# Attention kernel: the next unit's maxima spread over rows through DRAM, banks seeded by ScalarE at nearly all steps

## What was changed

The maxima no longer go through TensorE and a PSUM bank, except for the first unit. The sync engine's queue stores the 1,024 negated maxima (8 of 4 bytes in each partition) to a row in DRAM and loads that row back into all 128 partitions of `shift_t`. The row maxima run up to 8 steps ahead instead of 4, so that they end near step 8. All steps but the first two are seeded, apart from the second steps that follow a turned or projected output block; a seed waits for the copy out of its bank. The beside work stands ahead of the two value products of its block. Projections move from steps 0 and 6 to 0 and 2, sums from 2 to 4, the transposes of sums and outputs from 4 to 6, and GpSimd's mixing moves by some steps, with the same instructions.

```diff
+def lead(g):
+
+    return (min(g, 8) + 1) // 2 + min(max(g - 8, 0) // 8, 4)
+
+
 def maxima_in(g):
 
-    lo, hi = ((g * 3 + 1) // 2 if g < 8 else g + 4 for g in (g, g + 1))
+    lo, hi = (x + lead(x) for x in (g, g + 1))
     return range(min(UNIT + lo, STEPS), min(UNIT + hi, STEPS))
...
-    if p >= NP or s % UNIT not in (0, 6):
+    if p >= NP or s % UNIT not in (0, 2):
         return None
     what, q, n = (("k", p + 1, 0), ("k", p + 1, 1), ("q", p, 3), ("k", p + 1, 2),
-                  ("k", p + 1, 3), ("q", p + 1, 0), ("q", p + 1, 1), ("q", p + 1, 2))[s // UNIT * 2 + (s % UNIT == 6)]
+                  ("k", p + 1, 3), ("q", p + 1, 0), ("q", p + 1, 1), ("q", p + 1, 2))[s // UNIT * 2 + (s % UNIT == 2)]
...
+    if u in (NU - 2, NU - 1) and j in (0, 8, 10):
+        return JT + 3 * (u - NU + 2) + (0, 8, 10).index(j)
...
-    if _u and _j == 2:
+    if _u and _j == 4:
         _what.append(("sums", _u - 1))
     if projected_in(_g) is not None:
         _what.append(("projected", projected_in(_g)))
-    if _u and _j == 4:
+    if _u and _j == 6:
         _what += [("columns", _u - 1), ("rows", _u - 1)]
-    if _j == 12 and _u < NU - 1:
-        _what += [("shift", _u + 1)] * 2
...
     n, second = divmod(g, BLOCK)
-    return n > 0 and not (second and BESIDE[g - 1 - BLOCK])
+    return n > 0 and not (second and any(what in ("turned", "projected") for what, _ in BESIDE[g - 1 - BLOCK]))
...
+    shift_row = nc.dram_tensor("shift_dram", [2, 2 * CH], F32, kind="Internal").ap()
...
+                def spread_shift(u):
+
+                    sp.wait_ge(shift_ready, u + 1)
+                    sp.dma_start(shift_row[u % 2].rearrange("(a q) -> q a", q=P), shift[:, u % 2].rearrange("p h i -> p (h i)").bitcast(F32),
+                                 allow_slow_non_contiguous=True).then_inc(shift_out, 16)
+                    sp.wait_ge(shift_out, 16 * u)
+                    if u >= 2:
+                        sp.wait_ge(s_full, 2 * UNIT * (u - 1))
+                        sp.wait_ge(seed_in, seeds(UNIT * (u - 1) - 1))
+                    sp.dma_start(shift_t[u % 2][:].rearrange("p h q -> p (h q)").bitcast(F32), shift_row[u % 2].partition_broadcast(P)
+                                 ).then_inc(shift_in, 16)
...
+                    if j == 8 and u < NU - 1:
+                        spread_shift(u + 1)
...
-                        elif j in (4, 5, 6, 13):
-                            values(t + 1, (4, 5, 6, 13).index(j))
-                    if 7 <= j <= 12 and u:
-                        mix(u - 1, (j - 7) // 3, (j - 7) % 3)
+                        elif j < 8:
+                            values(t + 1, j - 4)
+                    if 9 <= j <= 14 and u:
+                        mix(u - 1, (j - 9) // 3, (j - 9) % 3)
...
-                    if j == 6 and u:
+                    if j == 8 and u:
...
-                def spread_shift(u, h):
-
-                    pe.wait_ge(shift_ready, u + 1)
-                    for i in range(4):
-                        ins = mm(shift_banks(u)[:, h, i * P:(i + 1) * P], shift[:, u % 2, i, h:h + 1].to_broadcast([P, P]),
-                                 ident_r[:], start=True, stop=True)
-                    if h:
-                        ins.then_inc(shift_turned, 1)
+                def spread_first_shift():
+
+                    pe.wait_ge(shift_ready, 1)
+                    for h in range(2):
+                        for i in range(4):
+                            ins = mm(mx_ps[:, h, i * P:(i + 1) * P], shift[:, 0, h, i:i + 1].to_broadcast([P, P]),
+                                     ident_r[:], start=True, stop=True)
+                    ins.then_inc(shift_turned, 1)
...
-                    if g:
-                        product(g - 2)
-                        product(g - 1)
                     for n, (what, of) in enumerate(BESIDE[g]):
                         first_read(g, n)
                         if what == "projection":
@@ -1159,12 +1171,13 @@
                             turn_sums(of)
                         elif what == "rows":
                             turn_rows(of)
-                        elif what == "shift":
-                            spread_shift(of, n)
                         elif what == "turned":
                             turn_acc(of)
                         elif what == "projected":
                             project_rows(of)
+                    if g:
+                        product(g - 2)
+                        product(g - 1)
...
-                    act.wait_ge(exp_done, 2 * g - 4 if g % BLOCK else 2 * g)
-                    act.wait_ge(shift_in, g // UNIT + 1)
-                    a(s_pair[pair_of(g)][:], shift_t[g // UNIT % 2][:].bitcast(F32), ACT.Copy).then_inc(seed_in, 1)
-
-                def shift_over(u):
-                    act.wait_ge(shift_turned, u + 1)
-                    if u >= 2:
-                        act.wait_ge(s_full, 2 * UNIT * (u - 1))
-                        act.wait_ge(seed_in, seeds(UNIT * (u - 1) - 1))
-                    a(shift_t[u % 2][:], shift_banks(u)[:], ACT.Copy).then_inc(shift_in, 1)
...
+                    if g % BLOCK:
+                        act.wait_ge(exp_done, 2 * g - 4)
+                        for what, of in BESIDE[g - 1 - BLOCK]:
+                            if what == "projection":
+                                act.wait_ge(kept, of + 1)
+                            elif what == "sums":
+                                act.wait_ge(sums_kept, of + 1)
+                            elif what == "columns":
+                                act.wait_ge(inv_known, of + 1)
+                            elif what == "rows":
+                                act.wait_ge(o_ready, of + 1)
+                    else:
+                        act.wait_ge(exp_done, 2 * g)
+                    if u == 0:
+                        act.wait_ge(shift_0_in, 1)
+                    else:
+                        act.wait_ge(shift_in, 16 * u)
+                    a(s_pair[pair_of(g)][:], shift_t[u % 2][:].bitcast(F32), ACT.Copy).then_inc(seed_in, 1)
...
-                for g in range(0, STEPS + BLOCK, BLOCK):
+                act.wait_ge(shift_turned, 1)
+                a(shift_t[0][:], mx_ps[:], ACT.Copy).then_inc(shift_0_in, 1)
+                for g in range(0, STEPS, BLOCK):
                     u, j = divmod(g, UNIT)
                     if u and j == 2:
                         outputs_over(u - 1)
-                    for what, of in dict.fromkeys(BESIDE[g - BLOCK]) if g else ():
+                    for step in (g, g + 1):
+                        exponential(step)
+                    if g + BLOCK < STEPS:
+                        seed(g + BLOCK)
+                    for what, of in BESIDE[g]:
                         if what == "projection":
                             keep(list(PROJECTIONS)[of])
                         elif what == "sums":
                             keep_sums(of)
                         elif what == "rows":
                             rows_over(of)
-                        elif what == "shift":
-                            shift_over(of)
                         elif what == "turned":
                             turned_over(of)
-                    for step in range(g, min(g + BLOCK, STEPS)):
-                        exponential(step)
-                    for step in (g + BLOCK, g + BLOCK + 1):
-                        if step < STEPS and seeded(step):
-                            seed(step)
+                    if g + BLOCK < STEPS and seeded(g + BLOCK + 1):
+                        seed(g + BLOCK + 1)
```

More of the change, by code:

```diff
@@ L489 @@
 CONSTS = 7
-LEAD = 20
 PBUF = 6
@@ L519, in turned_in @@
         return 2 * (u - UNIT - 1) + (j == 10)
-    if u in (NU - 2, NU - 1) and j in (0, 6, 10):
-        return JT + 3 * (u - NU + 2) + (0, 6, 10).index(j)
+    if u in (NU - 2, NU - 1) and j in (0, 8, 10):
+        return JT + 3 * (u - NU + 2) + (0, 8, 10).index(j)
     return None
@@ L603, in attend @@
         tops = sb("tops", [P, 2, 4, NCH, 2])
-        shift = sb("shift", [P, 2, 4, 2], F32R)
+        shift = sb("shift", [P, 2, 2, 4], F32R)
         ident_r = sb("ident_r", [P, P], F32R)
@@ L633, in attend @@
         mx_full, mx_free = sem("mx_full"), sem("mx_free")
-        shift_ready, shift_turned, shift_in, seed_in = sem("shift_ready"), sem("shift_turned"), sem("shift_in"), sem("seed_in")
+        shift_ready, shift_turned, shift_0_in, seed_in = sem("shift_ready"), sem("shift_turned"), sem("shift_0_in"), sem("seed_in")
+        shift_out, shift_in = sem("shift_out"), sem("shift_in")
         s_full, exp_done, av_step, o_out = sem("s_full"), sem("exp_done"), sem("av_step"), sem("o_out")
@@ L656, in bank_of @@
             return FIRST_BANK[key] if key in FIRST else beside("projection", PROJECTIONS[key])
-        def shift_banks(u):
-            return s_pair[next(pair_of(g) for g in BESIDE if ("shift", u) in BESIDE[g])] if u else mx_ps
         def sums_bank(u):
@@ L899, in maximum @@
```

(66 more changed lines are left out.)

## What the kernel has to compute

```python
x = x + rnn(layernorm(x))                     # x is 2 x 2048 x 256
h_in = layernorm(x)
q, k = h_in @ Wq, h_in @ Wk                   # 8 heads of 64
v = einsum('bthe,btek->bhtk', topk_mask(h_in @ Ws, 2) * sigmoid(h_in @ Ws), einsum('btd,edk->btek', h_in, Wv))
probs = softmax(q @ k.T * 64 ** -0.5)
out = einsum('bthe,bthk,ekd->btd', topk_mask(h_in @ Wd, 2), probs @ v, Wo)
x = x + out
```

## Baseline

| what | before |
|---|---|
| median of 3 runs | 1690.17 us |
| profiled execution, its own time | 1687.83 us |
| its span | 1686.0 us |
| TensorE busy | 1591.4 us, 94% |
| ScalarE busy | 1091.4 us, 65% |
| VectorE busy | 1088.7 us, 65% |
| GpSimd busy | 1297.8 us, 77% |
| granted clock, mean | 0.979 |
| load of a 512 KB token chunk, issue to landing | 4.2 us |

### Profiler output for the unedited kernel

How to read it: one execution, slowest core, us unless ns; L and a number is a source line. 1 busy time by engine, 2 the same in 40 slices (tenths; PEclk the granted TensorE clock), 3 DMA queues, 4 the chain that set the end, 5 groups by cost and what they waited for, 6 DMA issues and landing times. The chain is left out here.

```text
span 1686.0 us, 24531 instructions
## 1 busy us (share of the span) xinstructions
PE 1591.4 (94%) x8203; PEld 696.2 (41%) x8203; DVE 1088.7 (65%) x1530; ACT 1091.4 (65%) x1397; POOL 1297.8 (77%) x1090
## 2 busy tenths in 40 slices
PE   6977746999999999999999999999999999999997
PEld 5974412333333333333333334444444443333443
DVE  7118845766767777766777666666666667777731
ACT  3323313777777777777777776666666667787773
POOL 1006349698889999999999988888888889977774
PEclk9988877999999999999999999999999999999999
DMA  3004542111111111111111121111211211000002
GB/s 122 0 2 122 174 140 87 48 41 41 41 48 41 41 42 47 41 41 41 48 57 57 57 77 58 32 61 59 67 57 55 62 40 41 30 1 1 13 17 66
DMA packets 64120, 89.29 MB, mean 53 GB/s; under 512 B 5312, under 2 KB 45312, under 8 KB 63488
## 3 DMA queue, kind: packets, MB, share of 16 engines
q1 hardware_dynamic: 64000, 87.79, 16.6%
HBM read 67.32 MB, written 20.45 MB: 52 GB/s over the span
## 5 line engine op out<-in xcount | busy, mean ns | idle before, releaser
L898 DVE TENSOR_REDUCE tops<-mx_ps 128x2 f32<-128x1024 f32 x512 | 625.4, 1222 | 356.5 <-PE mx_ps L1015 355.8
L869 POOL TENSOR_TENSOR sum_hi<-sum_hi,probs 128x512 f32<-128x512 f32 x448 | 570.4, 1273 | 101.6 <-ACT probs L1199 88.8
L1199 ACT ACTIVATE probs<-s_ps 128x1024 f32<-128x1024 f32 x512 | 518.1, 1024 | 184.5 <-PE s_ps L1054 114.1
L1054 PE MATMUL s_ps<-q_s,k_s 64*128 64x512 f32 x2048 | 519.8, 597 | 0.4 <-ACT s_ps L1205 0.4
L1066 PE MATMUL av<-probs,v_sb 128*64 128x512 f32 x2048 | 495.8, 605 | 0.0
L1015 PE MATMUL mx_ps<-k_hi,q_hi 64*128 64x512 f32 x1024 | 323.0, 627 | 21.2 <-DVE tops L898 20.0
L1205 ACT ACTIVATE s_ps<-shift_t 128x1024 f32<-128x1024 f32 x327 | 330.2, 1024 | 8.1
L926 DVE TENSOR_TENSOR sum_ps<-probs,sum_ps 128x512 f32<-128x512 f32 x416 | 287.2, 690 | 27.1 <-ACT probs L1199 7.6
L1066 PEld LDWEIGHTS av<-probs,v_sb 128*64 128x64 f32 x2048 | 124.2, 136 | 281.3 <-issue 183.5
L1054 PEld LDWEIGHTS s_ps<-q_s,k_s 64*128 64x128 f32 x2048 | 183.8, 186 | 89.7 <-ACT s_ps L1205 46.3
L813 POOL TENSOR_TENSOR mixed_v<-xv_c,gates 128x640 f32<-128x640 f32 x128 | 158.4, 1259 | 65.1 <-DMA xv_c<-xv_dram 63.9
(11 more groups left out here) (120 smaller groups left out, 1286.8 us busy)
## 6 DMA issues: line engine op xcount, KB each, us to landing
xc<-x2t_dram SPq DMA_DIRECT2D x60, 512.0 KB, 4.2
xv_c<-xv_dram SPq DMA_DIRECT2D x64, 320.0 KB, 4.3
xv_dram<-tok_sb SPq DMA_DIRECT2D x32, 160.0 KB, 1.8
x_sb<-x SPq DMA_DIRECT2D x4, 1024.0 KB, 7.5
x_dram<-x_sb SPq DMA_DIRECT2D x8, 512.0 KB, 5.3
x2t_dram<-xn_t SPq DMA_DIRECT2D x8, 512.0 KB, 3.3
x<-x_dram SPq DMA_DIRECT2D x32, 128.0 KB, 3.6
out<-y SPq DMA_DIRECT2D x64, 64.0 KB, 2.0
```

The source lines that it names most:

```text
L869: e.tensor_tensor(a, a0, x, ALU.add).then_inc(hi_added, 1)
L898: v.tensor_reduce(tops[:, u % 2, i, c, :], mx_ps[:], AX.X, ALU.max).then_inc(mx_free, 1)
L1054: mm(s_ps[2 * pair_of(g) + h], k_s[p % 2][HALVES[h], j * P:(j + 1) * P], q_s[u % SLOTS][HALVES[h], :], start=False, stop=True, skip_group_ ...
L1199: a(probs[g % PBUF][:], s_pair[pair_of(g)][:], ACT.Exp, scale=SCALE).then_inc(exp_done, 2)
```

## Measured

Run time went down by 1.8%.

| what | before | after |
|---|---|---|
| median | 1690.34 us (4 runs) | 1659.64 us (4 runs, 1658.30 to 1661.36) |
| ratio, 95% interval | | 0.9821 (0.9804 to 0.9838) |
| span of the profiled execution | 1686.0 us | 1656.4 us |
| GpSimd busy, 650 to 1000 us | 330.45 of 350 us | 338.82 of 350 us |
| ScalarE busy in all | 1091.4 us | 1187.1 us |

A forecast was written before the change was run, and what follows sets the result against it. TensorE was taken to bound the attention stage, with GpSimd close behind. Savings of 2.1 us a unit, 65 us over 31 units, less 9 us for order and 11 us for GpSimd's waits: 1690 - 65 + 9 + 11 = 1645 us, range 1618 to 1685.

The forecast's parts named there:

- TensorE bounds the stage, and the spread is worth 1.0 us a unit: Attention stage, 650 to 1000 us: TensorE busy throughout; spreading the maxima costs it 1.0 us, 31 times.
- Five unseeded steps are worth 0.21 us each, 1.1 us a unit: Matmuls putting maxima into score banks: about 5 steps a unit lose them, saving TensorE 0.21 us each, 1.1 us a unit.
- The new order costs 0.3 us a unit: Beside work waits for its block's first exponential, the second seed for the bank copy: 0.3 us a unit lost, 9 us.
- GpSimd's waits cost 0.4 us a unit, 11 us in all: GpSimd's value loads, issued behind the second projection's, which moves to step 2: longer waits, 0.4 us a unit, 11 us.
- The trip through DRAM could outlast the lead in every unit: Store and load outlasting by 3 us would stall ScalarE in 31 units: about 1738 us; slower overall had chance 0.16.
- the 15 us reckoned: Time from the last maximum to the first seed, three and a half blocks, available to cover the store and load.

## Looking back

### Why the prediction was right in its direction and 15 us too low

The attention stage is 32 units (two heads, 512 queries each) of 16 steps, and a block is two steps. A step is seeded when ScalarE copies the negated row maxima into its score bank; otherwise TensorE puts them in with two matmuls. Beside work is what TensorE does in a block for other units: projections, sums, transposes, output products. The lead is how many steps ahead of the scores the row maxima are made. A steady unit is one of the units 3 to 13, counted from 0, which are alike.

The main cause of the measured 30.7 us is what TensorE no longer does. The matmuls that spread the next unit's maxima took 1.02 us of a block (5.37 to 4.35 us), and with them went the unseeded step behind them, 0.21 us (4.57 to 4.36 us). With the maxima through DRAM and the moved steps alone, the order of the work and the rule for seeds as before, the steady unit falls from 42.17 to 41.08 us and the kernel takes 1672.39 us in place of 1690.70; the whole change brings it to 40.44 us. So this part carries 1.09 of 1.73 us a unit: the 1.23 us of those two blocks less 0.14 us that the other blocks lose with the moved steps.

**TensorE bounds the stage, and the spread is worth 1.0 us a unit.** The worth of the spread was right, 1.02 us, and GpSimd does not bound the stage: with 19 us less of its work in 350 us the unit stays at 40.44 us. But TensorE is not alone. In a block without beside work its value products end at 850.26 us, VectorE's second maximum ends at 850.24, and the next block begins at 850.29. With the lead held at 5 steps VectorE's second maximum begins 0.31 us later in one such block, and the block takes 4.66 us in place of 4.35. That less work for TensorE alone would not shorten such a block further follows from this, but was not tried.

**Five unseeded steps are worth 0.21 us each, 1.1 us a unit.** Mis-sized. The price was read off the block behind the spread, which holds no beside work, and there it holds (4.57 to 4.36 us). The four steps behind projections, sums and transposes are worth 0.27 us together, 0.07 each: with these seeds alone undone the unit is 40.71 us in place of 40.44. (That kernel takes 1669.53 us in place of 1659.64, but 4.6 of these 9.9 us arise in the first 50 steps, mostly at a lower clock.) Where TensorE waits for VectorE a moment later in any case, the two matmuls fill that wait.

**The new order costs 0.3 us a unit.** Wrong in its sign. With the old rule for seeds on both sides, beside work first takes the unit from 41.08 to 40.71 us. With nearly all steps seeded the order is worth 3.4 us a unit: with the products put first again the copy out of the borrowed bank, the seed and the scores stand in a row at the end of the block, and the kernel takes 1752.72 us, 3.6% more than before the change.

**GpSimd's waits cost 0.4 us a unit, 11 us in all.** Wrong. (0.4 us over 31 units would be 12 us.) GpSimd is 97% busy from 650 to 1000 us, but its wait for value loads there fell from 11.3 to 7.6 us and did not grow, and taking 3.0 us off it in 24 of the units moves neither the steady unit nor the median (1660.75 us). Six `probs` buffers stand between it and TensorE.

**The trip through DRAM could outlast the lead in every unit.** It was named as the way to a slower kernel and left out of the sum. It takes 14 us (9.3 us for the store, 4.7 us for the load), close to the 15 us reckoned; but at the first seeds of units 1 and 2, for which the lead was 4 and 6 steps, ScalarE waits 8.8 us in two waits; all later waits for it come to 0.5 us.

**What the sum lacked was the start.** This is the step that failed: the sum has nothing for the first units, in which the trip is not yet covered and the lead grows. The gain of a steady unit was even larger than forecast, 1.73 against 1.4 us (2.1 less 0.3 and 0.4). But at the end of the third unit, by ScalarE's copy of `av`, the changed kernel is 15.2 us behind, where three steady gains would put it 5 us ahead. Of these 20 us:

- 5.5 us go to the first trips through DRAM: with the store in 32-byte pieces the kernel takes 1654.14 us. (The row in DRAM is then in another order, and queries get other queries' maxima; the work is the same.)
- 8.8 us go to four blocks in which the lead grows by one, 2.2 us each, since a third maximum has to pass VectorE while TensorE stands still for 1.9 us. With the lead held at 5 steps as well, three of these blocks fell back to their steady length, 6.7 us; a new wait of 0.30 us a unit took most of it back, and the kernel took 1651.76 us. The fourth block was not tried and is put at the same price.
- 1.8 us stand ahead of the first step, a stretch in which kernels alike up to there differ by 4.4 us.
- 2.1 us are no loss of time but of the mark: the copy of `av` stands 2.1 us later in its block than before.
- About 1.7 us stand in the last block of the first unit: with the faster store and no wait for the maxima it still takes 8.28 us, 3.9 us more than a steady one, of which the growing lead explains 2.2. The granted clock is 0.50 for 3 us of it, and its value products take 2.98 us in place of 1.94.

Beside the start two more things were off: a steady gain larger by 0.33 us brings 10 us over 31 units, and the last 16 units, which gain 1.39 us each and not 1.73, take back 5 us. So 45 + 10 - 20 - 5 gives the 30 us that were measured. That the forecast was 15 us off and not 25 is luck: it reckoned too little gain for a unit.

The Trainium skill, in "DMA: Bandwidth & Descriptors", section "Rules for kernel authors", says that a strided last dimension becomes one descriptor per element and should be made contiguous. The trace agrees: packets under 512 bytes grow by 32,736 (5,312 to 38,048), which is 31 times 1,024 + 32: in each of 31 rounds one packet for each of the 1,024 elements, and 32 more that were not looked into. With 128 pieces a store they grow by 4,960, 31 times 128 + 32; that store takes 1.4 us and not 9.3 us.

### What to carry to other kernels

Price an instruction on a full engine by putting it where it stands: the same two matmuls were worth 0.21 us in one block and 0.07 us on average in four others, where they filled a wait. A deeper lead isn't free. Each step of it is paid for once, in the round in which the lead grows, here with 2.2 us for one more maximum on VectorE with nothing to hide it. And a longer trip stalls the first rounds, before the lead is there; both belong in the sum as fixed terms beside the gain of a round. An engine that is 97% busy and has buffers between it and the critical path isn't yet a bound; taking work off it in one run settles that.

### What the runs showed of the hardware

- Storing 4 KB to DRAM took 9.3 us (median, issue to landing) in 1,024 pieces of 4 bytes and 1.4 us in 128 pieces of 32 bytes; the load of 4 KB into all 128 partitions that follows, 512 KB in all, took 4.7 us behind the one and 3.9 us behind the other.
- The granted clock was 1.00 from 280 us to the end before the change. In the changed kernel it averaged 0.57 from 322 to 326, from 329 to 333 and from 373 to 377 us, a mixture of 2.4 and 1.2 GHz, and was 1.00 in the rest of the stage. The first fall came just after TensorE had stood still for 1.87 us; with the faster store, and no wait for the maxima, this one was left and the other two were gone. A like standstill of 1.90 us ahead of 351.24 us brought no fall. In the stretch of a fall eight value matmuls took 2.98 to 3.23 us in place of 1.94. What brings the clock down was not shown.
- VectorE's reduction of 128x1024 maxima from PSUM takes 1.22 us. A third one in a block made the block 2.2 us longer: in this kernel TensorE's next pair can only start when the reduction has read `mx_ps`, and the next reduction only behind that pair.
